# Layer 0: the next chunk's weight rows inside the running chunk, its first values product ahead of the second feed-forward product

### What is the reference?

```python
att = exp((x @ attention_weights - max over tokens) * temperature)       # 16 heads
cumv = cumsum(einsum('bsi,ihk->bshk', x, values), axis=1)                # 16 x 64
attn_out = att[..., None] * cumv / (att * counts + 1e-30)[..., None]
op = attn_out.reshape(B, S, 1024) @ operator + vector[:, None, :]
res = relu(concatenate([x, op], -1) @ ff1 + ff1_bias) @ ff2 + ff2_bias + x
x = layernorm(res) * ln_gamma + ln_beta
```

### Which lines change?

VectorE makes the four pieces of the next chunk's weight rows behind the multiplications of steps 4 to 7 of the running chunk. GpSimd makes their low part right behind the chunk's last residue, ahead of its additions and of the layer norm's gain and shift. TensorE runs the next chunk's first values product ahead of its wait for the ReLU and of the second feed-forward product.

```diff
@@ gpsimd, for c in range(NC)
                 pool.wait_ge(dens, 2 * (c + 1))
                 if c >= 1:
-                    pool.wait_ge(alo, c * FT)
                     pool.wait_ge(pl, 2 + c * TC)
                 if c >= 2:
                     pool.wait_ge(shifted, (c - 1) * TC)
-                if c >= 1:
-                    lo_rows(c)
-                pool.wait_ge(los, c + 1)
+                if c == 0:
+                    pool.wait_ge(los, 1)
                 if c + 1 < NC:
                     denominators(c + 1)
                 for j in range(FT):
...
+                pool.wait_ge(alo, (c + 1) * FT)
+                if c + 1 < NC:
+                    lo_rows(c + 1)
+                    pool.wait_ge(los, c + 2)
@@ tensor
-            for c in range(NC):
+            def first_values(c):
                 pe.wait_ge(chi, (c + 1) * KF)
                 pe.wait_ge(clo, (c + 1) * KF)
                 values(c, 0)
+
+            first_values(0)
+            for c in range(NC):
                 spread(c, 0)
...
                 if c == NC - 1:
                     pe.wait_ge(f2d, c * TC)
+                else:
+                    first_values(c + 1)
                 pe.wait_ge(f1c, (c + 1) * KF)
@@ vector, for c in range(NC), for j in range(FT)
+                    if c + 1 < NC and j >= FT - PIECES:
+                        rows(c + 1, j - FT + PIECES)
 
                 if c + 1 < NC:
                     csum_lo(c + 1)
-                if c + 1 < NC:
-                    for i in range(PIECES):
-                        rows(c + 1, i)
```

### What does the profiler show before the change?

One profiled execution on the slowest core, in us unless ns is written; L12 is line 12 of the kernel. 1 busy time (PEld: TensorE's weight loads), 2 busy tenths in 40 slices (PEclk: granted clock), 3 DMA queues, 4 the chain that ended last, 5 costly groups with the idle time before them and its releaser, 6 DMA issues. The chain is left out here.

```text
span 1891.5 us, 37453 instructions
## 1 busy us (share of the span) xinstructions
PE 1752.7 (93%) x14461; PEld 1160.1 (61%) x14461; DVE 1433.0 (76%) x2470; ACT 1152.0 (61%) x2061; POOL 758.6 (40%) x674
## 2 busy tenths in 40 slices
PE   7999999998899999998999699999999999894697
PEld 5776589797533333346777455566666666483597
DVE  6666755765789999986887688788888888566795
ACT  3323333533178888875677577777777777543486
POOL 3456630373140411001665455545454454305143
PEclk9899999999779999998999799999999999997699
DMA  5000000201524212112779845545556555125463
GB/s 165 1 1 28 15 1 1 68 1 59 170 71 116 44 42 58 53 30 87 227 227 284 226 103 119 119 112 124 121 116 146 148 144 135 34 90 179 122 197 62
DMA packets 196193, 191.28 MB, mean 101 GB/s; under 512 B 64496, under 2 KB 154352, under 8 KB 195760
## 3 DMA queue, kind: packets, MB, share of 16 engines
q1 hardware_dynamic: 190768, 180.50, 35.5%
q0 software_dynamic: 3072, 4.20, 1.3%
q10 hardware_dynamic: 2176, 4.19, 0.6%
HBM read 121.20 MB, written 67.37 MB: 100 GB/s over the span
## 5 line engine op out<-in xcount | busy, mean ns | idle before, releaser
L1623 POOL TENSOR_SCALAR l3h_prob<-l3h_prob,l3h_inv 128x1024 f32<-128x1024 f32 x256 | 283.7, 1121 | 287.7 <-DVE l3h_inv L1583 287.7
L1576 DVE TENSOR_REDUCE l3h_nmax<-l3h_score 128x1 f32<-128x1024 f32 x256 | 309.4, 1214 | 14.5 <-PE l3h_score L1513 10.2
L1823 DVE TENSOR_REDUCE l2h_nm<-l2h_rowb 128x1 f32<-128x1024 f32 x256 | 302.5, 1218 | 21.9 <-PE l2h_rowb L1755 21.5
L1874 ACT ACTIVATE l2h_pT<-l2h_score 128x512 f32<-128x512 f32 x512 | 273.9, 597 | 51.4 <-PE l2h_score L1771 31.9
L1606 ACT ACTIVATE l3h_prob<-l3h_score,l3h_nmax 128x1024 f32<-128x1024 f32 x256 | 282.7, 1114 | 3.6 <-DVE l3h_nmax L1576 3.4
L1568 DVE COPY l3h_pT<-l3h_ring 128x512 f32<-128x512 f32 x256 | 175.9, 687 | 96.6 <-PE l3h_ring L1526 96.6
L1538 PE MATMUL l3h_out<-l3h_pT,l3h_vs 128*64 128x512 f32 x1024 | 247.3, 604 | 0.8 <-ACT l3h_osb L1599 0.8
L1570 ACT ACTIVATE l3h_pT<-l3h_ring 128x512 f32<-128x512 f32 x256 | 154.1, 602 | 141.6 <-PE l3h_ring L1526 141.6
L1526 PEld LDWEIGHTS l3h_ring<-ident,l3h_prob 64*128 64x128 f32 x4096 | 159.6, 138 | 126.9 <-POOL l3h_prob L1623 111.0
L1526 PE MATMUL l3h_ring<-ident,l3h_prob 64*128 64x64 f32 x4096 | 177.0, 226 | 8.9 <-POOL l3h_prob L1623 6.4
L1785 PE MATMUL l2h_out<-l2h_pT,l2h_vs 128*32 128x256 f32 (+1 forms) x1792 | 160.1, 431 | 0.0
(11 more groups left out here) (484 smaller groups left out, 4179.7 us busy)
## 6 DMA issues: line engine op xcount, KB each, us to landing
q3first<-l_q SPq DMA_DIRECT2D x64, 256.0 KB, 4.3
l3h_Q<-l_q SPq DMA_DIRECT2D x64, 256.0 KB, 4.2
l_q<-l3qkv_hi SPq DMA_DIRECT2D x16, 512.0 KB, 5.2
l_q<-l3qkv_lo SPq DMA_DIRECT2D x16, 512.0 KB, 4.3
l_k<-l3qkv_hi SPq DMA_DIRECT2D x16, 512.0 KB, 4.5
l_k<-l3qkv_lo SPq DMA_DIRECT2D x16, 512.0 KB, 3.5
k3first<-l_k SPq DMA_DIRECT2D x64, 128.0 KB, 4.4
l3h_vs<-l_v SPq DMA_DIRECT2D x32, 256.0 KB, 2.8
```

The costliest lines, as they stand in the source:

```text
L1576: dve.tensor_reduce(self.nmax[:, g % 4:g % 4 + 1], self.score[g % 2][:, :], AX.X, ALU.max, negate=True).then_inc(self.maxes, 1)
L1623: pool.tensor_scalar(self.prob[:, q, :], self.prob[:, q, :], self.inv[:, q:q + 1], self.vscale, ALU.mult, ALU.mult).then_inc(self.scaled, 1)
L1823: dve.tensor_reduce(self.nm[:, mr % 2, at:at + 1], self.rowb[h][:, :], AX.X, ALU.max, negate=True).then_inc(self.maxes, 1)
L1874: act.activation(self.pT[:, g % 4, h, c * C:(c + 1) * C], self.score[v % 3][:, :], ACT.Exp).then_inc(self.exps, 1)
```

### How fast was the old version?

| what | value |
|---|---|
| median of 3 runs | 1898.47 us |
| the three runs | 1898.62, 1898.47, 1887.8 us |
| the profiled execution | 1893.17 us, its span 1891.5 us |
| mean granted clock | 0.95 of full speed |
| busy share | PE 93%, DVE 76%, ACT 61%, POOL 40% |

### What happened to the run time?

Change in run time: +0.23%.

The changed kernel takes 1899.26 us (median of 20 runs, 1895.22 to 1902.65), the kernel before 1896.56 us (20 runs, 1887.8 to 1900.91): 1.0023 of the time before, 95% interval 1.0014 to 1.0033, a little slower. The profiled execution has a span of 1894.1 us, against 1891.5 us. The last chunk's second feed-forward product begins at 187.57 us, against 186.69 us. In the profiles after, line 597 is 595 of before, 609 is 607, 617 is 615, 662 is 655, 764 is 757 and 716 is 709.

A forecast was written before the change was run, and what follows sets the result against it. The prediction took TensorE, busy 93% of the span, to bound layer 0. Waits of 6.7 us less 3.7 us lost in chunk 0 gave 3 us, some 2.5 us after GpSimd's queue: likeliest 1896 us, range 1884 to 1903 us.

The forecast's parts named there:

- the removed waits: TensorE between layer 0's chunks: waits for the ReLU, 2.6 us, and for weight rows, 4.1 us, together 6.7 us to be had.
- the loss of chunk 0: VectorE, chunk 0: two pieces ahead of the last multiplication make it 3.1 to 4.4 us later; 3.7 us taken as lost.
- a little less: Head of chunk 2: GpSimd's longer queue may hold up the first residue, trimming the gain from 3 to some 2.5 us.
- VectorE carries the pieces of chunks 1 and 2 for nothing: VectorE, chunks 1 and 2: idle time between two multiplications about matches a piece's 1.54 or 2.19 us, so no cost expected.
- 0.87 us of the ReLU's wait count by themselves: TensorE ahead of the second feed-forward product: ReLU waits counted as a separate term, 2.6 us without the last chunk's.
- all of the difference lies in layer 0: Whole kernel: the change only closes TensorE's gaps between layer 0's chunks, some 2.5 us gained, 0.13% of the time.

### Why the forecast had the wrong side

The forecast was 1896 us, some 2.5 us faster; the kernel came out 1.0023 of before (1.0014 to 1.0033), 1899.26 against 1896.56 us. The time lies in the range given, which was as wide as the spread of the runs; the side is wrong.

**The main cause** is that the pieces of the next chunk's weight rows, put behind VectorE's multiplications of steps 4 to 7, make a chunk's last multiplications late. TensorE then waits for the last residues, and the three chunk ends grew from 4.76, 4.51 and 4.50 us to 7.50, 6.23 and 6.24 us: 6.2 us lost, about what the removed waits were worth. The forecast had put down the loss of chunk 0; the 3.5 us of chunks 1 and 2 it had at nothing. With only the pieces moved to earlier steps the first two ends went back to 4.77 and 4.51 us, the whole kernel to 1890.56 us, and layer 0 cut out by itself from 205.00 to 200.75 us. The third end stayed at 5.97 us, as other work fills VectorE there. A second loss of about 4.5 us comes from GpSimd's queue between chunks 1 and 2 (the first point below).

- **That TensorE's waits between chunks (for the ReLU and for the next chunk's weight rows) were there to be taken, 6.7 us: half right.** The waits went. Two of the three places kept what that was worth (1.8 and 2.8 us). At the head of chunk 2 nothing was kept: the stretch from the last products of chunk 1 to those of chunk 2 grew by 2.2 us. GpSimd has 13.9 us of work between two residues (the low parts that the operator product needs) there (low rows, additions, gain and shift, denominators), and the change only reorders it, so the first operator product waited 4.18 us, and eight matmuls behind the gap ran at half the clock, as eight did before behind a wait of 1.82 us. The forecast put this down as "a little less". With GpSimd's denominators moved behind its second residue the wait was 1.27 us and the stretch 4.5 us shorter; with the pieces moved as well, layer 0 alone took 196.91 us instead of 200.75 us (3.4 us of this by the traces).
- **That VectorE carries the pieces of chunks 1 and 2 for nothing: this is the step that failed.** It set idle time of 2.3 us between two multiplications against a piece of 1.54 to 2.19 us, priced where it stood before, between the chunks. Inside a chunk a piece took 2.51 us. The first piece also stands behind the layer norm (1.7 us in chunk 1, 2.3 us in chunk 2), so the step with both lasted 4.62 and 4.41 us. The later steps with a piece last 3.12 us against TensorE's 3.02 us, so the lateness is never made up: the last multiplication of chunk 1 began 3.56 us after its spread, against 1.13 us before. What fills the step is the piece's product of 16x128: 0.28 us by itself, 1.27 us where GpSimd's subtraction of 1.26 us began 0.14 us ahead of it. Each multiplication sets off the high part and then that subtraction, which meets the piece's product in seven of the eight steps. This part is read from the traces; no run took the meeting away and left the pieces where they are. The two chunks lost 1.72 and 1.74 us at their ends.
- **That chunk 0 loses 3.7 us behind the two scans: the mechanism was right, the size too large.** The last multiplication came 2.9 us later and the chunk end grew by 2.74 us. The two pieces took 1.60 and 1.57 us, and the second scan ran 0.46 us shorter than before.
- **That 0.87 us of the ReLU's wait count by themselves:** not so. With the first values product alone moved ahead the kernel took 1896.22 us, 1.0005 of before (0.9985 to 1.0024); the wait moved into that for the rows. Only with the rows out of the way does it count, as it did in the sum.
- **That all of the difference lies in layer 0: not so.** Layer 0 by itself went from 203.05 to 205.00 us, 1.0 us of it by the traces from the first spread on. A stretch at 1.2 GHz in layer 2, whose code is the same, lasted 54 us in the changed kernel's trace and 50 us in that of before, and layer 2's attention 1.6 us longer. What decides that length stays open. The clock also helped: 3.1 us that the changed kernel gained in chunk 1 by the two traces are a stretch at 1.2 GHz that only the kernel before had there, and no run shows that the change took it away.

The Trainium skill, page "SBUF — State Buffer", section "Who interferes with whom", says that a VectorE instruction with two inputs in SBUF contends with a GpSimd instruction that reads SBUF, that the lock on the shared port pair is exclusive, and that the order of issue decides who blocks. The trace agrees: in chunk 1 the piece's product ends 0.15 us behind GpSimd's subtraction (103.45 and 103.30 us), and takes 0.28 us where none runs.

### What carries over to other kernels?

Idle time on an engine is not room for work: price the piece at the place where it is to run, beside what runs there, and ask whether the step then stays below the bounding engine's step, because the lateness of one step was carried here to the end of the chunk. When work is only reordered on a queue that feeds the bounding engine, add up the queue between two of its deliveries; here the waits that were taken away came back there, as 4.18 us. Where identical code behind the change shifts the time by several microseconds through the clock, measure the changed stage by itself before adding up edits.

### What was not expected of the hardware?

A VectorE product of only 16 partitions and 128 columns took 1.27 us instead of 0.28 us because of one GpSimd instruction, more than four times its own length. And TensorE's clock stayed at 1.2 GHz in layer 2 for 44 to 61 us in four kernels that share the code of that layer; in all four the clock fell in a stretch of 10 us in which TensorE was busy for 7.1 to 7.5 us only, and in the changed kernel, and with the pieces and the denominators both moved, it was still low in two stretches in a row in which the profile shows TensorE busy for the full 10 us.
